# One gram matmul instead of three, a state update in wider matmuls, and other fillers in a recurrent scan

### What is the reference?

```python
def step(carry, inp):                      # 112 times, one after the other
    S, m = carry                           # [8, 512, 16] each
    xi, ki, qi, di = inp
    eps = di / (1.0 + di * sum(ki * ki))
    err = einsum('bdn,bn->bd', S, ki) - xi
    m = 0.9 * m + (eps * err)[..., None] * ki[:, None, :]
    S = S - newton_schulz(m)               # one step
    return (S, m), einsum('bdn,bn->bd', S, qi)

def newton_schulz(G):
    X = G.T / (norm(G) + 1e-7)
    A = X @ X.T                            # the gram matrix, 16 x 16
    return (3.4445 * X + (-4.775 * A + 2.0315 * A @ A) @ X).T
```

### What was edited?

The matrix product of the gram matrix with itself is one matmul in place of three that add into one bank. What the two others added is made by GpSimd (`gram_in`, the gram matrix plus a scaled unit matrix) and joined by VectorE (`q_one`), from which ScalarE then makes `q_now`. The state update over four tiles takes three matmuls in place of four, one of them 256 columns wide. Fillers have 64 columns in place of 128; the one at the end of the step is gone, and there is one behind the momentum rows. The loops of TensorE, VectorE and GpSimd hold four pairs of steps in their body in place of one.

```diff
+UNROLL = 4
+FILL = 64
 TensorE
-            def s_update(m_old, cs):
-                for c in cs:
-                    last = mm(st_bank[:, c * P:(c + 1) * P], flat_p, m_old[:, c, :], start=False, stop=False,
-                              skip_group_check=True)
-                return last
-            def keep_busy(to):
-                mm(to[:, 2 * P:3 * P], block_ones[:, :], ident[:, :], start=True, stop=True)
+            def s_update(m_old, lo, hi):
+                return mm(st_bank[:, lo * P:hi * P], flat_p, m_old[:, lo:hi, :].rearrange("p c n -> p (c n)"),
+                          start=False, stop=False, skip_group_check=True)
+            def keep_busy(to, n):
+                mm(to[:, 2 * P:2 * P + n], block_ones[:, :], ident[:, 0:n], start=True, stop=True)
...
-            with pe.Fori(0, L // PAIR) as i:
-                for par in range(PAIR):
+            with pe.Fori(0, L // PAIR // UNROLL) as turn:
+                for k in range(UNROLL * PAIR):
+                    i, par = turn * UNROLL + k // PAIR, k % PAIR
...
                     mk_rows(next_rows(1 - par, ROWS), m_old)
+                    keep_busy(bank[0], FILL)
...
-                    s_update(m_old, (0, 1))
+                    s_update(m_old, 0, 1)
...
-                    s_update(m_old, (2,))
+                    early = 3 - par
+                    s_update(m_old, 1, early)
...
-                    s_update(m_old, (3,)).then_inc(s_ready, 1)
+                    s_update(m_old, early, C).then_inc(s_ready, 1)
...
-                    keep_busy(y1_bank)
+                    keep_busy(y1_bank, FILL)
...
-                    pe.wait_ge(eyen_ready, t + 1)
-                    mm(up_bank[:, 2 * N:3 * N], flat_g, eye_bn[:, :], start=True, stop=False)
-                    mm(up_bank[:, 2 * N:3 * N], flat_g, gram[:, :], start=False, stop=False)
-                    mm(up_bank[:, 2 * N:3 * N], ident[:, :], eye_n4[:, :], start=False, stop=True).then_inc(gram2_ready, 1)
-                    keep_busy(bank[0])
+                    pe.wait_ge(bd_ready, t + 1)
+                    mm(up_bank[:, 2 * N:3 * N], flat_g, gram[:, :], start=True, stop=True).then_inc(gram2_ready, 1)
 VectorE, between the coefficients of the error rows and the reciprocal of a later step
+                dve.wait_ge(gram2_ready, t + 1)
+                dve.wait_ge(in_ready, t + 1)
+                v.scalar_tensor_tensor(q_one[:, :], gram_in[:, :], n2, up_bank[:, 2 * N:3 * N],
+                                       ALU.mult, ALU.add).then_inc(q1_ready, 1)
 ScalarE
-                act.wait_ge(gram2_ready, t + 1)
+                act.wait_ge(q1_ready, t + 1)
                 act.wait_ge(r5_ready, t + 1)
-                a(q_now[:, :], bank[5][:, 2 * N:3 * N], ACT.Copy, scale=r5).then_inc(q_ready, 1)
+                a(q_now[:, :], q_one[:, :], ACT.Copy, scale=r5).then_inc(q_ready, 1)
 GpSimd
-                pt(gram_bd[:, :, :], spread(gram[:, :], 2, B), mask_cb[:, :, :], ALU.mult)
-                pt(eye_n4[:, :], eye_ab[:, :], n4.broadcast_to([P, N]), ALU.mult).then_inc(eyen_ready, 1)
+                pt(gram_bd[:, :, :], spread(gram[:, :], 2, B), mask_cb[:, :, :], ALU.mult).then_inc(bd_ready, 1)
+                pt(eye_n[:, :], eye_ab[:, :], n2.broadcast_to([P, N]), ALU.mult).then_inc(eyen_ready, 1)
+                pool.wait_ge(eyen_ready, t + 1)
+                pt(gram_in[:, :], gram[:, :], eye_n[:, :], ALU.add).then_inc(in_ready, 1)
```

More of the change, by code:

```diff
@@ L153, in decoder_kernel @@
         eye_ab = sb("eye_ab", [P, N])
-        eye_n4 = sb("eye_n4", [P, N])
+        eye_n = sb("eye_n", [P, N])
+        gram_in = sb("gram_in", [P, N])
+        q_one = sb("q_one", [P, N])
         eye_bc = sb("eye_bc", [P, N])
@@ L296, in decoder_kernel @@
         ebn_ready, ka4_ready = sem("ebn_ready"), sem("ka4_ready")
-        rowu_ready, gramu_ready, gram_ready = (
-            sem("rowu_ready"), sem("gramu_ready"), sem("gram_ready"))
+        rowu_ready, gramu_ready, gram_ready, bd_ready = (
+            sem("rowu_ready"), sem("gramu_ready"), sem("gram_ready"), sem("bd_ready"))
         n4_ready, n5_ready, r5_ready, y1_ready, y2_ready = (
             sem("n4_ready"), sem("n5_ready"), sem("r5_ready"), sem("y1_ready"), sem("y2_ready"))
-        wbd_ready, gram2_ready, eyen_ready = sem("wbd_ready"), sem("gram2_ready"), sem("eyen_ready")
-        q_ready, pbd_ready, kbd_ready = sem("q_ready"), sem("pbd_ready"), sem("kbd_ready")
+        wbd_ready, gram2_ready, eyen_ready, in_ready = (
+            sem("wbd_ready"), sem("gram2_ready"), sem("eyen_ready"), sem("in_ready"))
+        q1_ready, q_ready, pbd_ready, kbd_ready = sem("q1_ready"), sem("q_ready"), sem("pbd_ready"), sem("kbd_ready")
         s_ready, sb_ready, now_ready, yt_ready, gated = (
@@ L529, in _ @@
             for _ in range(WARM):
-                keep_busy(up_bank)
+                keep_busy(up_bank, P)
             pe.wait_ge(eps_ready, 1)
@@ L587, in _ @@
                     pe.wait_ge(mb_ready, t + 1)
-                    pe.wait_ge(eyen_ready, t + 1)
-                    mm(up_bank[:, 2 * N:3 * N], flat_g, eye_bn[:, :], start=True, stop=False)
-                    mm(up_bank[:, 2 * N:3 * N], flat_g, gram[:, :], start=False, stop=False)
-                    mm(up_bank[:, 2 * N:3 * N], ident[:, :], eye_n4[:, :], start=False, stop=True).then_inc(gram2_ready, 1)
-                    keep_busy(bank[0])
+                    pe.wait_ge(bd_ready, t + 1)
+                    mm(up_bank[:, 2 * N:3 * N], flat_g, gram[:, :], start=True, stop=True).then_inc(gram2_ready, 1)
             pe.wait_ge(pbd_ready, LEAD + L)
             pe.wait_ge(sb_ready, LEAD + L)
-            s_update(m_t[1], range(C)).then_inc(s_ready, 1)
+            s_update(m_t[1], 0, C).then_inc(s_ready, 1)
             pe.wait_ge(now_ready, L + 1)
@@ L1020, in _ @@
             invert(1, PAIR + 1)
-            with dve.Fori(0, L // PAIR) as i:
-                for par in range(PAIR):
+            with dve.Fori(0, L // PAIR // UNROLL) as turn:
+                for k in range(UNROLL * PAIR):
+                    i, par = turn * UNROLL + k // PAIR, k % PAIR
                     step(par, i * PAIR + par, i)
@@ L1517, in _ @@
             next_pair(0, first=True)
-            with pool.Fori(0, L // PAIR) as i:
-                for par in range(PAIR):
+            with pool.Fori(0, L // PAIR // UNROLL) as turn:
+                for k in range(UNROLL * PAIR):
+                    i, par = turn * UNROLL + k // PAIR, k % PAIR
                     step(par, i * PAIR + par, i)
```

### Where does the old version spend its time?

One profiled execution on the slowest core, in us unless ns is written; L12 is line 12 of the kernel. 1 busy time (PEld: TensorE's weight loads), 2 busy tenths in 40 slices (PEclk: granted clock), 3 DMA queues, 4 the chain that ended last, 5 costly groups with the idle time before them and its releaser, 6 DMA issues.

```text
span 1517.5 us, 29891 instructions
## 1 busy us (share of the span) xinstructions
PE 1420.4 (94%) x9960; PEld 1084.4 (71%) x9960; DVE 686.9 (45%) x2189; ACT 507.0 (33%) x1500; POOL 430.0 (28%) x1543
## 2 busy tenths in 40 slices
PE   3989999999999999999999999999899999989994
PEld 1467888878878887888888778888756666666552
DVE  6486344434344443434444464344345655643223
ACT  1345333333333333333333353333034444422121
POOL 0025333333333333333333353333111111202112
PEclk8999555555555555555555595555899999979997
DMA  3031000000000000000000000000030100141012
GB/s 103 1 113 35 0 0 0 0 1 0 0 0 0 0 0 1 0 0 0 0 0 0 1 0 0 0 0 0 29 154 16 31 15 15 42 167 32 30 42 66
DMA packets 15917, 34.03 MB, mean 22 GB/s; under 512 B 6944, under 2 KB 10912, under 8 KB 14688
## 3 DMA queue, kind: packets, MB, share of 16 engines
q1 hardware_dynamic: 13760, 28.04, 5.5%
q0 software_dynamic: 2112, 5.51, 1.2%
HBM read 29.87 MB, written 5.51 MB: 23 GB/s over the span
## 4 chain that ended last, share of the span: by engine, by line
PE 87%; DVE 5%; issue 3%; ACT 3%; DMA 1%; POOL 1%; POOLq 0%; DVEq 0%; SPq 0%; ACTq 0%
PE bank L512 16%; PE spread_banks L620 6%; PE spread_banks L551 5%; PE bank L544 4%; PE bank L518 4%; PE spread_banks L518 4%; PE bank L589 4%; PE bank L501 4%; PE bank L591 3%; PE bank L579 3%; PE bank L590 3%; PE bank L604 3%; DVE g_row L977 3%; PE spread_banks L791 2%; PE bank L489 2%
## 5 line engine op out<-in xcount | busy, mean ns | idle before, releaser
L977 DVE SCALAR_TENSOR_TENSOR g_row<-bank,phase,eps_row 128x128 f32<-128x128 f32 x112 | 39.3, 351 | 269.1 <-PE bank L544 269.1
L512 PE MATMUL bank<-outer,p_bd 128*128 128x128 f32 x448 | 147.8, 456 | 0.0
L512 PE MATMUL bank<-m_b,p_bd 128*128 128x128 f32 x456 | 147.0, 449 | 0.2 <-POOL p_bd L1513 0.2
L1513 POOL TENSOR_TENSOR p_bd<-q_now,mask_b 128x128 f32<-128x128 f32 x112 | 45.4, 406 | 300.9 <-ACT q_now L1329 300.9
L1329 ACT ACTIVATE q_now<-bank,cols 128x16 f32<-128x16 f32 x112 | 30.6, 273 | 290.1 <-PE bank L591 290.1
L512 PEld LDWEIGHTS bank<-outer,p_bd 128*128 128x128 f32 x448 | 104.2, 304 | 31.9 <-issue 31.0
L512 PEld LDWEIGHTS bank<-m_b,p_bd 128*128 128x128 f32 x456 | 106.9, 306 | 12.2 <-issue 10.6
L620 PE MATMUL spread_banks<-tables,arena 128*112 128x375 f32 x256 | 106.0, 499 | 9.2 <-ACT arena L1364 7.1
L1076 DVE TENSOR_REDUCE arena<-spread_banks 112x1 f32<-112x375 f32 x128 | 70.0, 547 | 80.6 <-PE spread_banks L620 79.8
L551 PE MATMUL spread_banks<-g_row,block_ones 32*128 32x128 f32 x896 | 85.9, 471 | 13.6 <-DVE g_row L977 4.9
L551 PEld LDWEIGHTS spread_banks<-g_row,block_ones 32*128 32x128 f32 x896 | 54.6, 289 | 61.5 <-DVE g_row L977 61.5
(11 more groups left out here) (277 smaller groups left out, 3206.8 us busy)
## 6 DMA issues: line engine op xcount, KB each, us to landing
tables<-in_w_r SPq DMA_DIRECT2D x8, 1536.0 KB, 11.5
arena<-in_ctx_t SPq DMA_DIRECT2D x8, 375.0 KB, 3.1
rows_dram<-in_c_zero SPq DMA_DIRECT2D x1, 1792.0 KB, 8.3
arena<-rows_dram POOLq DMA_DIRECT2D x14, 128.0 KB, 2.3
out_dram<-w_out POOLq DMA_DIRECT2D x14, 128.0 KB, 2.0
arena<-in_w_shared SPq DMA_DIRECT2D x1, 1536.0 KB, 7.5
mask_i<-in_mask SPq DMA_DIRECT2D x8, 187.5 KB, 3.7
arena<-in_xt SPq DMA_DIRECT2D x1, 896.0 KB, 4.8
```

What stands on the lines that cost most here:

```text
L512: last = mm(st_bank[:, c * P:(c + 1) * P], flat_p, m_old[:, c, :], start=False, stop=False, skip_group_check=True)
L977: v.scalar_tensor_tensor(g_row[:, :], e_bank[:, 0:P], phase[:, par:par + 1], eps_row[:, :], ALU.mult, ALU.mult).then_inc(g_ready, 1)
```

### What were the times without the change?

| what | value |
|---|---|
| three timed runs | 1516.16, 1557.12, 1567.12 us; median 1557.12 us |
| profiled execution | 1519.2 us |
| its span | 1517.5 us |
| TensorE matmul, busy | 1420.4 us, 94% |
| TensorE weight load, busy | 1084.4 us, 71% |
| VectorE, ScalarE, GpSimd, busy | 687, 507, 430 us |
| mean granted TensorE clock | 0.69 of full speed |

### What was predicted before the run?

TensorE at 1.2 GHz was taken to set the scan's pace; net about 1.5 of 9.06 us a step, times 112, is 168 us; 1,557 - 168 = 1,389 us, less about 30 us for clock: 1,360 us, range 1,220 to 1,410.

### Did it help?

Faster: a run takes 6.3% less time than it did.

The changed kernel takes 1426.45 us (median; 1424.99 to 1426.83), against 1542.89 us (1516.16 to 1567.12) for the kernel before on the same chip. The ratio is 0.937, 95% interval 0.930 to 0.943: faster, but the time lies above the predicted range of 1,220 to 1,410 us.

A forecast was written before the change was run, and what follows sets the result against it.

The forecast's parts named there:

- the end of the step: End of each scan step on TensorE: two of three small matmuls and a full filler go, saving about 1.55 us.
- the new filler: Filler behind the momentum rows: TensorE hardly waits there, so some 0.2 us of it delays the spreading of g.
- the state update: State update in each scan step: wider matmuls load fewer weights, saving an estimated 0.2 us.
- VectorE's new operation: New VectorE step ahead of the next g_row: may cost about 0.1 us in each step.
- the clock: TensorE's clock in the scan: denser work brings a few more 2.4 GHz stretches, some 2 us a step, about 30 us.
- The longer loops: Unrolled loop bodies: priced at nothing; if engines waited for instructions, over 3 us per step, about 1,700 us (slower: 0.02).

### Why was the prediction right in its direction and missed its range?

**The main cause.** The kernel became faster because TensorE, at 1.2 GHz the engine that sets the pace of the scan, has less to do in each step. One gram matmul in place of three is most of it: with that part alone (and the sum on VectorE that it needs; update, fillers and loops as before), a step at the low clock went from 9.08 to 8.22 us. The full change has 8.00 us. Of its gain of 1.075 us a step, 0.86 us is the gram part. The filler at the end of the step, now gone, gave another 0.63 us (from the gram matmul to the next error matmuls 1.16 us with the gram part alone, 0.53 us with the full change), and the new filler took 0.51 us back; some 0.1 us more was not taken apart. Over 112 steps 1.075 us are 120 us, against 116 us between the medians (1542.89 and 1426.45 us). That they agree so closely is partly luck, since the kernel before took from 1516 to 1567 us. In its profiled execution a second stretch at 2.4 GHz, of some seven steps, saved some 25 us against steps of 9.08 us, so the scan became only 88 us shorter there.

**Right: the end of the step.** The prediction took 1.55 us off there, for two small matmuls and a full filler that stood one behind the other with nothing else holding TensorE up. The timeline after shows 1.47 us less from the gram matmul to the next error matmuls, and with the new filler taken out again a step was 9.08 - 7.50 = 1.58 us shorter than before.

**Mis-sized: the new filler.** The filler behind the momentum rows was priced at 0.2 us of delay, though the prediction itself saw hardly a wait there into which the rest could fall. With it taken out the step fell from 8.00 to 7.50 us: it costs 0.51 us at the low clock. 64 columns are not half the price of 128: with the gram part alone, cutting two fillers from 128 to 64 columns gave 0.10 us a step together.

**Wrong: the state update.** Fewer and wider matmuls were to save 0.2 us for weight loads, an estimate with no row behind it, and no run shows such a saving. With four matmuls of 128 columns put back, the step stayed at 8.00 us. Two of 128 columns took 0.99 us from start to next start, one of 256 columns 1.00 us. The Trainium skill, page "TensorE: Matmul & The Clock Gate", section "Back-to-back issue gap", has the gap between matmuls that follow one another grow in step with the columns at the low clock. These two spacings agree with it in proportion, but not in size: by its N / 1.2 ns a matmul of 128 columns is an estimated 107 ns, and these fp32 matmuls took 0.50 us. The fillers don't agree even in proportion, as 64 columns cost nearly as much as 128.

**No cost seen: VectorE's new operation.** The sum that joins the gram product on VectorE was priced at 0.1 us ahead of g_row. At the low clock g_row starts 0.73 us behind the start of the error matmuls after the change and 0.81 us before it.

**Wrong for the change as made: the clock.** The prediction held that fewer short matmuls in less time would give more stretches at 2.4 GHz, worth 30 us. The changed kernel has only the first eight steps at that level, as many as before, and lacks the later stretch that the profile of before shows (some seven steps). For the gram part by itself the idea held: with one gram matmul in place of three and the fillers left as they were, the first stretch of the profiled execution lasted 28 steps in place of eight and a second one followed, and the kernel took 1329 to 1423 us. What the prediction left out is that the shorter fillers take this away. With the gram part alone and short fillers there was hardly a step at 2.4 GHz, and 1462.56 us. With fillers of 128 columns in place of 64 and nothing else altered, the changed kernel ran its first 28 steps at 2.4 GHz and took 1383.38 us, though its step at the low clock is 0.11 us longer. Each step at 2.4 GHz was also worth more than the 2 us of the prediction: 8.00 - 5.00 = 3.00 us.

**The size of the miss.** The miss of 66 us (1,360 against 1,426) is two terms: 1.075 instead of 1.5 us a step, some 48 us over 112 steps, and 30 us for stretches of high clock that did not come; the sum of 78 us is a little more than the miss, since the prediction started from 1,557 us and the kernel before took 1,543 us beside the new one.

**The longer loops.** They were priced at nothing, and at the low clock they neither stall nor help. The two steps about a turn of the loop take 8.26 + 7.75 = 16.01 us, as the pairs inside do (8.13 + 7.88). No run had the longer loops alone; stretches of 28 steps at 2.4 GHz came with loops of either length.

**What stays open.** What lifts the clock in the middle of the scan (at about 868 us before, at about 528 us with the gram part alone) was not found: TensorE had had no wait above 0.2 us in the 18 us ahead of it in both, and had been at the low clock all that while, as it was for hundreds of us in which nothing rose. Nor was it found what ended the stretches of eight steps, before and after the change: no wait of TensorE above 0.5 us and no table load stands there. With fillers of 64 columns the first stretch lasted eight steps with one of them behind the momentum rows and hardly any with both at the old places; that difference was not taken apart.

### What carries over to other kernels?

Where one engine's queue is full, price a matmul by the time from its start to the next start, and a filler too: it is free only if the timeline shows a wait in which it fits. Filler matmuls are worth their time only if they hold the clock; look at the granted clock by stretch, with and without them, before they are shortened or dropped, since here half-length fillers cost nearly as much as full ones and held little, and none at all was faster (1355.44 us) than the short ones (1426.45 us). And look for a wait that ends a stretch of high clock: here the stretches that lasted longest ended at a table load of ScalarE, which returns every 28 steps.

### What did the runs show of the hardware?

TensorE's busy share says nothing of its clock here: over 100 us its records covered 100.00 us, and the granted clock was 0.50. The Trainium skill, "TensorE: Matmul & The Clock Gate", section "What's actually happening", calls the throttled state the default, which activity releases. Several scans did start at 1.00 behind the row of filler matmuls ahead of them, though no run took that row away to show that it was the cause. But steady work did not keep the throttle off: the clock of the changed kernel fell to 0.50 after eight steps in which TensorE waited at most 0.3 us at a time, and stayed there from 152 to 232 us while its records covered 80.00 of 80 us.

With one gram matmul in place of three and nothing else altered, a stretch at 1.00 that had lasted 28 steps ended at one wait of TensorE for 2.74 us, behind a table load of 1.28 us. The Trainium skill, "ScalarE: Activation LUTs", section "What ACT_TABLE_LOAD costs", gives about 1283 ns for the load and 2.66 us together with a drain. The trace has the 1.28 us; ScalarE was idle for 2.25 us ahead of it, and how much of that is the drain it does not show. What that load costs here is more than its wait: a step at 1.2 GHz behind it takes 8.22 us in place of 5.34 us (two steps of the same run, from 117.28 to 127.95 us).
